# Head of an eight-core kernel for two conditioned attention layers: another order of GpSimd and VectorE work, another place for one lower part, an early table load, row-tiled matmuls ahead of the first transposes

## The chip, the cores and the metric

One Trainium2 chip, eight cores (dies of cores 0 to 3 and 4 to 7). Each core works on 4 of the 32 sequences and exchanges nothing with the others. The metric is the device time of the slowest core in microseconds; three runs of the kernel before gave 203.08, 203.15 and 203.30 us. Each core has TensorE (PE; PEld is its weight load), VectorE (DVE), ScalarE (ACT), GpSimd (POOL) and SyncE (SP), which issues most DMAs.

## The reference, cut to what matters

Two layers run one behind the other on x of 32 x 128 x 512 with a condition of 32 x 1024. The first is linear attention with a softmax over the features of Q and over the time of K, the second softmax attention; both end in FiLM, SiLU, an output projection and a residual.

```python
xn = _layernorm(x, norm_scale, norm_bias)
q = xn @ Wq + bq; k = xn @ Wk + bk; v = xn @ Wv + bv
k = jnp.where(mask, -jnp.inf, k); v = jnp.where(mask, 0.0, v)
q = softmax(q, axis=-1)          # 16 heads of 32
k = softmax(k, axis=2)           # over time
attn = jnp.einsum('bhse,bhsd->bhed', k, v)
y = jnp.einsum('bhtd,bhed->bhte', q, attn)
scale, shift = jnp.split(jax.nn.silu(emb) @ film_emb_W + film_emb_b, 2, axis=-1)
h = _layernorm(y, ...) * (1.0 + scale[:, None, :]) + shift[:, None, :]
x = x + jax.nn.silu(h) @ film_out_W + film_out_b
...
att = jax.nn.softmax(jnp.einsum('bnhl,bmhl->bnmh', q, k) + (1.0 - mask) * -1000000.0, axis=2)
y = jnp.einsum('bnmh,bmhl->bnhl', att, v)
...
```

## The kernel before, in words

The four sequences of a core are two pairs; a pair in a layer is a unit u (0 and 1 in the first layer, 2 and 3 in the second). Each engine has its own program, written out by hand in the order in which it runs, and they meet at semaphores only. So an instruction that waits holds everything behind it on its engine.

All large products are made in three parts for accuracy: an operand is cut into an upper part (`w_hi`, `xT_hi`, fp32r) and the rest (`w_lo`, `xT_lo`), and TensorE adds hi x hi, hi x lo and lo x hi. The upper part of a weight is a cast on ScalarE (`upper`, line 497), the lower part a subtraction, on GpSimd (`lower`, line 402) or on VectorE (`lower_weight`, line 1106), as the list `ON_VECTOR` says.

The weights come as a stream of 32 pieces of 512 KB (`PIECES`) through a ring `raw` of four slots. SyncE issues a piece (`load`, line 312) as soon as the one four places before it has been used: for a weight, when its lower part is formed, for a part of the embedding weights, when TensorE has multiplied it. Pieces 0 to 3 are K's and Q's halves of the first layer, 4 and 5 V's, then eight of the embedding, then O's.

The head (the first 50 us) runs so. SyncE loads x of the first pair in one DMA, pieces 0 and 1, the bias rows, pieces 2 and 3, x of the second pair and the wide rows (1 MB). TensorE keeps busy with 18 products of the identity (`keep_warm`, line 692), turns the normalised x (`turn_x(0)`, line 701), makes 6 more, and goes on with K (`k0`, lines 736, 741, 757), Q (`q0`, lines 715 to 719), V (`v_rows`) and two pieces of the embedding after each (`embed`, line 860), then `turn_x(1)`, `turn_k(0)` (line 789), `turn_q(0)`, `v_times_k` (line 804). VectorE makes the statistics (`x_stats`, 1069), normalises (`x_norm`, 1079), scales half of the turned x (1088), cuts it (`x_parts`, 1095 to 1100), forms the bias rows (`rows_parts`, 1302, and `offsets`, 1295) and Q's lower parts, shifts K and Q by their maxima (`k_shift` 1113 and 1116, `q_shift` 1132 and 1135), and forms the masks (`masks`, 1278 to 1281), which `turn_k(0)` waits for. GpSimd takes the root of the variance (`root`, 369 and 371), forms the second lower part of K, sets `attn`, clears `k_wide` and `q_wide` (`clear_wide`, 407; the second layer reads them), forms V's lower parts, takes `root(1)`, scales K by the inverse of its sums (`k_scale`, 394) and adds a bias to x (`bias_res`, 388).

Of the kernel before, what the change touches and what calls it, by code (L numbers as in the profile page):

```python
# [63 lines left out]
ON_VECTOR = [PLACE["w", 0, KW, 0], PLACE["w", 0, QW, 0], PLACE["w", 0, QW, 1]]  # L64
# [5 lines left out]
WARM_START, WARM_TURNED, WARM_TAIL = 18, 6, 16  # L70

# [27 lines left out]
def build():  # L99
# [14 lines left out]
    with ExitStack() as ctx:  # L114
# [51 lines left out]
        idle = sb("idle", [P, 1])  # L166
        k_wide = sb("k_wide", [P, C, 2, HC, T], F32R)
# [73 lines left out]
        x_in = [sem(f"x_in{p}") for p in range(PAIRS)]  # L241
        ring_in = [sem(f"ring_in{r}") for r in range(RING)]
# [65 lines left out]
        def _(sp):  # L308
# [29 lines left out]
            sp.dma_start(res[:, 0], x_dram[0]).then_inc(x_in[0], 16)  # L338
# [25 lines left out]
        def _(pool):  # L364
# [44 lines left out]
            def v_mask(p, s):  # L409
# [12 lines left out]
                                    base=0, pattern=[[-1, P]], channel_multiplier=1).then_inc(ident_done, 1)  # L422
            nc.gpsimd.memset(cond_pad[:], 0.0).then_inc(zeroed, 1)
# [4 lines left out]
            pool.wait_ge(consts_done, 2)  # L428
            root(0)

            lower(0, KW, 1)
# [4 lines left out]
            pool.wait_ge(attn_cleared, 1 + HC)  # L436
            clear_wide(k_wide[:])
            clear_wide(q_wide[:, 1, 0:2])
            clear_wide(q_wide[:, 1, 2:4])
            lower(0, VW, 0)  # L440
            lower(0, VW, 1)
            root(1)
# [46 lines left out]
        def _(act):  # L489
# [115 lines left out]

            upper(0, KW, 0)
# [81 lines left out]
        def _(pe):  # L688
# [4 lines left out]

            def turn_x(u):
# [16 lines left out]
            def by_rows(out, m, s, lhs_hi, lhs_lo, row=False):  # L711
# [6 lines left out]
                if row:  # L718
                    last = nc.tensor.matmul(out, pick_q[:], rows[:, 0, :], start=False, stop=True)
# [8 lines left out]
            def by_columns(bank, m, f, stop, first_of=None):  # L728
# [5 lines left out]
                for c in range(C):  # L734
                    for w in (w_hi, w_lo):
                        nc.tensor.matmul(out, w[:, m, c, f * P:(f + 1) * P], xT_hi[:, c].rearrange("p s t -> p (s t)"),  # L736
                                         start=(c == 0 and w is w_hi), stop=False)
                if first_of is not None:
                    pe.wait_ge(xlo_done, 2 * first_of + 2)
                for c in range(C):  # L740
                    last = nc.tensor.matmul(out, w_hi[:, m, c, f * P:(f + 1) * P], xT_lo[:, c].rearrange("p s t -> p (s t)"),  # L741
                                            start=False, stop=(stop and c == C - 1))
                return out, last

            def k0(p, h):
                if h == 0:
                    need(pe, qT_done, p)
                if p == 0 and h == 0:
                    weights_ready(pe, 0, KW)
# [11 lines left out]
            def q0(p, s):  # L761
                if p == 0 and s == 0:
                    weights_ready(pe, 0, QW)
                    pe.wait_ge(picks_cleared, 4)
                    pe.wait_ge(rows_done, 2)
# [194 lines left out]
            keep_warm(WARM_START)  # L960
            turn_x(0)
# [98 lines left out]
        def _(dve):  # L1060
            link = chained(dve, chain)

            def x_stats(u):
# [4 lines left out]
                for s in range(2):  # L1068
# [431 lines left out]
```

## Time and profile before

| | |
|---|---|
| median of 3 runs | 203.15 us (203.08 to 203.30) |
| span of the profiled execution, slowest core (2) | 201.1 us |
| spans of the eight cores | 196.7 to 201.1 us |
| TensorE busy | 176.5 us, 88% |
| VectorE busy | 141.8 us, 71% |
| ScalarE busy | 64.5 us, 32% |
| GpSimd busy | 74.6 us, 37% |
| DMA | 23.35 MB, mean 116 GB/s |

The spans leave out what lies before a core's first and after its last instruction, hence the difference to the median. The busy shares are means over stages with different limits. In the first fifth of the span TensorE's share is well below its mean, while the DMA queues are full from about 4 to 20 us; from 36 us on TensorE is nearly always busy. The chain of waits gives TensorE 57%, VectorE 24%, issue 8%, DMA 6%, GpSimd 1% of the span. "Issue" is time in which the engine waited for nothing that the profile shows. A wait is put down to the one that came last by the profile, and an instruction that is held inside its own execution shows as a long duration, not as a wait.

### The profile page before, as it was taken

How to read it: one execution, taken by the hardware profiler on the slowest of the kernel's cores; microseconds unless marked ns; L12 is line 12 of the kernel's file. 1: busy time of each engine (PE TensorE's matmuls, PEld its weight loads, DVE VectorE, ACT ScalarE, POOL GpSimd, SP SyncE). 2: the span in 40 equal slices, each digit the busy share in tenths (PEclk: the TensorE clock that was granted, in tenths of full speed). 3: DMA queues.
4: the chain of work that ended last, by engine and by line, in shares of the span. 5: the costliest groups of instructions: out<-in, count | busy, mean ns of one | idle time of the engine just before them, and what ended most of it. 6: DMA issues, size and time to landing. Idle time of an engine off the chain costs nothing.

```text
span 201.1 us, 3529 instructions; the slowest of 8 cores (196.7 to 201.1 us)
## 1 busy us (share of the span) xinstructions
PE 176.5 (88%) x1128; PEld 145.8 (72%) x1128; DVE 141.8 (71%) x280; ACT 64.5 (32%) x104; POOL 74.6 (37%) x73
## 2 busy tenths in 40 slices
PE   6647809999997888869989799999999999999993
PEld 6647707766896666768949467678999787788971
DVE  4489998896598999877795539842657897223771
ACT  0292141116425137364124100355322410334440
POOL 2259775490091823919890201104614020201100
PEclk9996976999999999999999999999999999999999
DMA  4999056326884060231458995000005093100002
GB/s 98 284 318 337 23 183 236 108 100 209 259 259 114 7 205 1 68 140 46 166 108 226 256 195 161 0 3 0 0 3 104 11 173 83 52 3 0 0 0 104
DMA packets 12331, 23.35 MB, mean 116 GB/s; under 512 B 1173, under 2 KB 7317, under 8 KB 12186
## 3 DMA queue, kind: packets, MB, share of 16 engines
q1 hardware_dynamic: 12024, 23.09, 40.4%
q8 instruction: 9, 0.15, 0.3%
q10 hardware_dynamic: 290, 0.05, 0.2%
q14 instruction: 8, 0.07, 0.1%
HBM read 18.94 MB, written 1.05 MB: 99 GB/s over the span
## 4 chain that ended last, share of the span: by engine, by line
PE 57%; DVE 24%; issue 8%; DMA 6%; POOL 1%; ACT 1%; DVEq 1%; SPq 0%; POOLq 0%; ACTq 0%
PE bank_y L839 4%; PE bank_y L953 4%; DMA raw<-stream 4%; PE bank_t L953 4%; PE bank_t L860 4%; DVE rows_raw L1295 3%; PE bank_a L928 3%; PE bank_a L736 3%; PE bank_a L715 3%; PE bank_b L928 3%; PE bank_b L715 3%; DMA res<-x 3%; DVE yz L1216 2%; DVE xt L1079 2%; PE bank_b L736 2%
## 5 line engine op out<-in xcount | busy, mean ns | idle before, releaser
L402 POOL TENSOR_TENSOR w_lo<-raw,w_hi 128x1024 fp32r<-128x1024 f32 x13 | 32.0, 2477 | 27.5 <-ACT w_hi L497 27.5
L736 PE MATMUL bank_a<-xT_hi,w_hi 128*128 128x256 f32 x64 | 17.2, 300 | 2.8 <-DVE xT_hi L1095 2.8
L497 ACT CAST w_hi<-raw 128x1024 fp32r<-128x1024 f32 x16 | 16.1, 1043 | 7.7 <-PE bank_a L757 4.7
L412 POOL TENSOR_TENSOR v<-v,cols_sb 128x512 f32<-128x512 f32 x4 | 4.5, 1117 | 33.9 <-DVE v L1148 33.9
L736 PE MATMUL bank_a<-xT_hi,w_lo 128*128 128x256 f32 x64 | 16.8, 293 | 0.0
L736 PEld LDWEIGHTS bank_a<-xT_hi,w_hi 128*128 128x128 f32 x64 | 12.7, 199 | 3.1 <-issue 3.1
L692 PE MATMUL bank_a<-ident 128*128 128x128 f32 x80 | 11.9, 318 | 1.9 <-POOL ident L421 1.9
L692 PEld LDWEIGHTS bank_a<-ident 128*128 128x128 f32 x80 | 11.5, 233 | 1.9 <-issue 1.9
L736 PEld LDWEIGHTS bank_a<-xT_hi,w_lo 128*128 128x128 f32 x64 | 12.8, 200 | 0.0
L1216 DVE TENSOR_SCALAR yz<-yz,y_moments,y_rstd 128x512 f32<-128x512 f32 x8 | 10.0, 1248 | 3.6 <-POOL y_rstd L379 3.6
L715 PE MATMUL bank_b<-w_hi,xT_hi 128*128 128x512 f32 x16 | 7.5, 470 | 5.5 <-DVE bias_rows L1302 5.5
L376 POOL TENSOR_TENSOR y_rstd<-y_moments,eps 128x1 f32<-128x1 f32 x8 | 1.9, 239 | 25.6 <-DVE y_moments L1212 25.6
L741 PE MATMUL bank_a<-xT_lo,w_hi 128*128 128x256 f32 x64 | 11.0, 296 | 0.0
L591 ACT ACTIVATE prob<-bank_a,score_off 128x512 f32<-128x512 f32 x8 | 5.5, 688 | 15.9 <-PE bank_a L932 15.7
L1226 DVE TENSOR_SCALAR yz<-bank_y,film 128x128 f32<-128x128 f32 x28 | 9.5, 399 | 1.1 <-PE bank_y L825 1.1
L1201 DVE RECIPROCAL y_sum<-bank_y 128x16 f32<-128x16 f32 (+1 forms) x5 | 1.2, 233 | 12.6 <-PE bank_y L953 12.6
L715 PE MATMUL bank_a<-w_hi,xT_hi 128*128 128x512 f32 x24 | 9.7, 403 | 0.0
L388 POOL TENSOR_TENSOR res<-res,wide_rows 128x1024 f32<-128x1024 f32 x4 | 9.7, 2429 | 0.0
L741 PEld LDWEIGHTS bank_a<-xT_lo,w_hi 128*128 128x128 f32 x64 | 9.4, 203 | 0.3 <-issue 0.2
L860 PE MATMUL bank_t<-raw,cond_pad 128*32 128x512 f32 x64 | 8.3, 603 | 1.3 <-DMA raw<-stream 1.3
L715 PE MATMUL bank_a<-w_lo,xT_hi 128*128 128x512 f32 x24 | 9.4, 392 | 0.0
L715 PEld LDWEIGHTS bank_b<-w_hi,xT_hi 128*128 128x128 f32 x16 | 3.5, 221 | 7.1 <-issue 6.5
(189 smaller groups left out, 477.9 us busy)
## 6 DMA issues: line engine op xcount, KB each, us to landing
raw<-stream SPq DMA_DIRECT2D x32, 512.0 KB, 5.4
q_wide<-qT SPq DMA_DIRECT2D x8, 256.0 KB, 6.5
res<-x SPq DMA_DIRECT2D x2, 512.0 KB, 8.5
wide_rows<-wide SPq DMA_DIRECT2D x1, 1024.0 KB, 14.2
k_wide<-kT SPq DMA_DIRECT2D x8, 128.0 KB, 2.8
out<-res SPq DMA_DIRECT2D x4, 256.0 KB, 2.1
cols_sb<-cols ACTq DMA_DIRECT2D x1, 46.0 KB, 8.7
mask_cols_sb<-mask_cols ACTq DMA_DIRECT2D x1, 2.0 KB, 5.7
```

Of the source, the lines that this page charges most:

```text
L388: nc.gpsimd.tensor_tensor(out=res[:, pair(u)], in0=res[:, pair(u)], in1=wide[:, n:n + 1, :].broadcast_to([P, 2, D]), op=ALU.add).then_inc( ...
L402: nc.gpsimd.tensor_tensor(out=w_lo[:, m, 2 * h:2 * h + 2].rearrange("p c d -> p (c d)"), in0=raw[:, slot_of(i)], in1=w_hi[:, m, 2 * h:2 * ...
L497: nc.scalar.copy(w_hi[:, m, 2 * h:2 * h + 2].rearrange("p c d -> p (c d)"), raw[:, slot_of(i)]).then_inc(w_upper, 1)
L692: nc.tensor.matmul(bank_a[:, 1, 0:P], ident[:], ident[:], start=True, stop=True)
L715: nc.tensor.matmul(out, lhs_hi(c, s), w[:, m, c, :], start=(c == 0 and w is w_hi), stop=False)
L736: nc.tensor.matmul(out, w[:, m, c, f * P:(f + 1) * P], xT_hi[:, c].rearrange("p s t -> p (s t)"), start=(c == 0 and w is w_hi), stop=False)
L741: last = nc.tensor.matmul(out, w_hi[:, m, c, f * P:(f + 1) * P], xT_lo[:, c].rearrange("p s t -> p (s t)"), start=False, stop=(stop and c ...
L860: last = nc.tensor.matmul(bank_t[tile * DH:(tile + 1) * DH, 0], cond_pad[:, k + j, :], raw[:, slot_of(pieces[j]), h * D:(h + 1) * D], star ...
L928: nc.tensor.matmul(bank, kT[:, ks, c, s, :], q_wide[:, qs, c, s].rearrange("p h t -> p (h t)"), start=(k == 0), stop=False)
L953: last = nc.tensor.matmul(bank[:, c // 2, k * V1:(k + WIDE) * V1], prob[:, n % 4, h, :], v1[:, s, c * HC + h:c * HC + h + WIDE, :].rearran ...
L1216: nc.vector.tensor_scalar(yz[:, s], yz[:, s], y_moments[:, s, 0:1], y_rstd[:, s:s + 1], ALU.subtract, ALU.mult).then_inc(y_normed, 1)
L1226: last = nc.vector.tensor_scalar(z[:, s, c], z_bank(u, s, c), film[:, layer(u), 0, c, n:n + 1], film[:, layer(u), 1, c, n:n + 1], ALU.mult ...
```

## The change

On SyncE x of the first pair is loaded in two DMAs, one for each sequence, with a semaphore each. On GpSimd the setting of `attn` goes to the start, `root(0)` follows, the second lower part of K leaves GpSimd for VectorE (between `x_parts(0)` and `rows_parts(1)`), V's lower parts and `root(1)` come next, and the three clears go behind them. Two small memsets are added, of the tensors that the new warming matmuls read. On ScalarE a tanh of one column loads the activation table ahead of the first cast. On TensorE four rounds of twelve small matmuls follow the 18 products: four that read 32 rows each of a cleared fp32r tensor, four that read 32 rows each of a cleared bf16 tensor, four that write 32 partitions each. In K's columns the products with `w_lo` go behind those with `xT_lo` (in all units), so that the wait for K's second lower part lies behind them for the first block; and Q's wait for the bias rows goes to its last product.

```diff
--- before.py
+++ after.py
@@ -61,13 +61,14 @@
           + [("w", 1, OW, h) for h in range(2)])
 PLACE = {piece: i for i, piece in enumerate(PIECES)}
 
-ON_VECTOR = [PLACE["w", 0, KW, 0], PLACE["w", 0, QW, 0], PLACE["w", 0, QW, 1]]
+ON_VECTOR = [PLACE["w", 0, m, h] for m in (KW, QW) for h in range(2)]
 UPPERS = [i for i, x in enumerate(PIECES) if x[0] == "w"]
 ON_POOL = [i for i, x in enumerate(PIECES) if x[0] == "w" and i not in ON_VECTOR]
 
 
 
 WARM_START, WARM_TURNED, WARM_TAIL = 18, 6, 16
+WARM_ROUNDS = 4
 
 
 def layer(u):
@@ -164,6 +165,7 @@
         shift_rows = sb("shift_rows", [P, P], BF16)
         pick = sb("pick", [P, 2 * H], BF16)
         idle = sb("idle", [P, 1])
+        warm_act = sb("warm_act", [P, 1])
         k_wide = sb("k_wide", [P, C, 2, HC, T], F32R)
 
 
@@ -239,6 +241,7 @@
 
 
         x_in = [sem(f"x_in{p}") for p in range(PAIRS)]
+        x_second_in, warm_cleared = sem("x_second_in"), sem("warm_cleared")
         ring_in = [sem(f"ring_in{r}") for r in range(RING)]
         (cols_in, rows_in, mask_cols_in, mask_row_in, wide_in, k_spread_in, q_spread_in, stored) = [
             sem(n) for n in "cols_in rows_in mask_cols_in mask_row_in wide_in k_spread_in q_spread_in stored".split()]
@@ -335,7 +338,8 @@
                     sp.wait_ge(out_read, 2 * u + s + 1)
                     sp.dma_start(out_dram[pair(u)][:, s], res[:, pair(u), s]).then_inc(stored, 16)
 
-            sp.dma_start(res[:, 0], x_dram[0]).then_inc(x_in[0], 16)
+            sp.dma_start(res[:, 0, 0], x_dram[0][:, 0]).then_inc(x_in[0], 16)
+            sp.dma_start(res[:, 0, 1], x_dram[0][:, 1]).then_inc(x_second_in, 16)
             load(0)
             load(1)
             sp.wait_ge(rows_cleared, 1)
@@ -420,26 +424,26 @@
             pool.wait_ge(zeroed, 1)
             nc.gpsimd.affine_select(out=ident[:], in_=ident[:], compare_op=ALU.not_equal, fill=1.0,
                                     base=0, pattern=[[-1, P]], channel_multiplier=1).then_inc(ident_done, 1)
+            nc.gpsimd.memset(u_hi[:, 0, 0, :].bitcast(F32), 0.0).then_inc(warm_cleared, 1)
+            nc.gpsimd.memset(shift_rows[:], 0.0).then_inc(warm_cleared, 1)
             nc.gpsimd.memset(cond_pad[:], 0.0).then_inc(zeroed, 1)
             nc.gpsimd.memset(row_is_lo[:], -1.0).then_inc(zeroed, 1)
             nc.gpsimd.memset(ones[:], 1.0).then_inc(ones_done, 1)
             nc.gpsimd.memset(pick_q[:].bitcast(F32), 0.0).then_inc(picks_cleared, 1)
             nc.gpsimd.memset(pick_off[:].bitcast(F32), 0.0).then_inc(picks_cleared, 1)
-            pool.wait_ge(consts_done, 2)
-            root(0)
-
-            lower(0, KW, 1)
             nc.gpsimd.memset(attn[:], 0.0).then_inc(attn_cleared, 1)
             pool.wait_ge(attn_cleared, 1)
             for j in range(HC):
                 nc.gpsimd.memset(attn[DH * j:DH * j + DH, :, :, j, DH:V1], 1.0).then_inc(attn_cleared, 1)
             pool.wait_ge(attn_cleared, 1 + HC)
+            pool.wait_ge(consts_done, 2)
+            root(0)
+            lower(0, VW, 0)
+            lower(0, VW, 1)
+            root(1)
             clear_wide(k_wide[:])
             clear_wide(q_wide[:, 1, 0:2])
             clear_wide(q_wide[:, 1, 2:4])
-            lower(0, VW, 0)
-            lower(0, VW, 1)
-            root(1)
             k_scale(0, 0)
             k_scale(0, 1)
             bias_res(0)
@@ -603,6 +607,8 @@
             act.dma_start(mask_row[64:65], mask_row_dram).then_inc(mask_row_in, 16)
             act.dma_start(cols[:], cols_dram).then_inc(cols_in, 16)
 
+            act.wait_ge(consts_done, 2)
+            nc.scalar.activation(warm_act[:], eps[:, 0:1], ACT.Tanh)
             upper(0, KW, 0)
             upper(0, KW, 1)
             act.wait_ge(cols_in, 16)
@@ -691,6 +697,16 @@
                 for _ in range(products):
                     nc.tensor.matmul(bank_a[:, 1, 0:P], ident[:], ident[:], start=True, stop=True)
 
+            def keep_warm_tiled(rounds):
+
+                for _ in range(rounds):
+                    for tensor in (u_hi[:, 0, 0, :], shift_rows):
+                        for j in range(HC):
+                            part = slice(DH * j, DH * j + DH)
+                            nc.tensor.matmul(chunk_bank[j][:, 0:P], tensor[part, :], tensor[part, :], start=True, stop=True)
+                    for j in range(HC):
+                        nc.tensor.matmul(bank_t[DH * j:DH * j + DH, 0, 0:P], ident[:, 0:DH], ident[:], start=True, stop=True)
+
             def turn_x(u):
 
                 pe.wait_ge(x_normed, 2 * u + 2)
@@ -716,6 +732,8 @@
                 for c in range(C):
                     last = nc.tensor.matmul(out, lhs_lo(c, s), w_hi[:, m, c, :], start=False, stop=(not row and c == C - 1))
                 if row:
+                    pe.wait_ge(picks_cleared, 4)
+                    pe.wait_ge(rows_done, 2)
                     last = nc.tensor.matmul(out, pick_q[:], rows[:, 0, :], start=False, stop=True)
                 return last
 
@@ -732,13 +750,17 @@
                     pe.wait_ge(xhi_a, first_of + 1)
                     pe.wait_ge(xhi_v, first_of + 1)
                 for c in range(C):
-                    for w in (w_hi, w_lo):
-                        nc.tensor.matmul(out, w[:, m, c, f * P:(f + 1) * P], xT_hi[:, c].rearrange("p s t -> p (s t)"),
-                                         start=(c == 0 and w is w_hi), stop=False)
+                    nc.tensor.matmul(out, w_hi[:, m, c, f * P:(f + 1) * P], xT_hi[:, c].rearrange("p s t -> p (s t)"),
+                                     start=(c == 0), stop=False)
                 if first_of is not None:
                     pe.wait_ge(xlo_done, 2 * first_of + 2)
                 for c in range(C):
-                    last = nc.tensor.matmul(out, w_hi[:, m, c, f * P:(f + 1) * P], xT_lo[:, c].rearrange("p s t -> p (s t)"),
+                    nc.tensor.matmul(out, w_hi[:, m, c, f * P:(f + 1) * P], xT_lo[:, c].rearrange("p s t -> p (s t)"),
+                                     start=False, stop=False)
+                if first_of == 0:
+                    weights_ready(pe, 0, KW)
+                for c in range(C):
+                    last = nc.tensor.matmul(out, w_lo[:, m, c, f * P:(f + 1) * P], xT_hi[:, c].rearrange("p s t -> p (s t)"),
                                             start=False, stop=(stop and c == C - 1))
                 return out, last
 
@@ -746,7 +768,7 @@
                 if h == 0:
                     need(pe, qT_done, p)
                 if p == 0 and h == 0:
-                    weights_ready(pe, 0, KW)
+                    pe.wait_ge(w_upper, UPPERS.index(PLACE["w", 0, KW, 1]) + 1)
                 for f in (2 * h, 2 * h + 1):
                     out, _ = by_columns(bank_a, KW, f, False, p if f == 0 else None)
                     if p == 0 and f == 0:
@@ -761,8 +783,6 @@
             def q0(p, s):
                 if p == 0 and s == 0:
                     weights_ready(pe, 0, QW)
-                    pe.wait_ge(picks_cleared, 4)
-                    pe.wait_ge(rows_done, 2)
                 if p == 1 and s == 0:
                     x_read(1)
                 by_rows(bank_b[:, s], QW, s, x_hi, x_lo, row=True).then_inc(q_done, 1)
@@ -958,6 +978,8 @@
 
             pe.wait_ge(ident_done, 1)
             keep_warm(WARM_START)
+            pe.wait_ge(warm_cleared, 2)
+            keep_warm_tiled(WARM_ROUNDS)
             turn_x(0)
             keep_warm(WARM_TURNED)
             k0(0, 0)
@@ -1066,6 +1088,8 @@
                 else:
                     dve.wait_ge(out_read, 2 * (u - PAIRS) + 2)
                 for s in range(2):
+                    if (u, s) == (0, 1):
+                        dve.wait_ge(x_second_in, 16)
                     nc.vector.bn_stats(stats[:, s, :], res[:, pair(u), s, :]).then_inc(stats_done, 1)
                 dve.wait_ge(stats_done, 2 * u + 2)
                 nc.vector.memset(idle[:], 0.0)
@@ -1324,6 +1348,7 @@
             dve.wait_ge(cols_in, 16)
             x_scale(0)
             x_parts(0)
+            lower_weight(KW, 1)
             rows_parts(1)
             offsets()
             lower_weight(QW, 0)
```

## Rows read from the trace of the kernel before

**Rows 1.** Cores: span and mean granted clock, the two slowest.
```profile
core 2: 201.1 us, clock 0.975
...
core 7: 200.7 us, clock 0.966
```

**Rows 2.** Chain that ended last, in time: start us, us, what.
```profile
29.73 3.75 PE bank_b L715 x8
...
46.96 0.87 PE bank_y L789 x8
...
50.84 1.10 PE bank_y L804 x8
```

**Rows 3.** VectorE's timeline, core 2: start us, us, line, operation, out<-in, count.
```profile
13.65 2.40 DVE L1095 CAST xT_hi<-xt 128x512 fp32r<-128x512 f32 x1
...
17.94 6.50 DVE L1295 TENSOR_SCALAR rows_raw<-rows_raw 1x512 f32<-1x512 f32 x2
24.47 2.36 DVE L1106 TENSOR_TENSOR w_lo<-raw,w_hi 128x1024 fp32r<-128x1024 f32 x2
26.75 2.83 DVE L1302 SCALAR_TENSOR_TENSOR bias_rows<-rows_hi,row_is_lo,rows_raw 128x512 fp32r<-128x512 f32 x1
...
34.73 0.99 DVE L1079 TENSOR_SCALAR xt<-res,moments,rstd 128x512 f32<-128x512 f32 x2
...
42.54 2.23 DVE L1280 TENSOR_TENSOR valid<-valid,none_left 128x4 f32<-128x4 f32 x1
...
48.17 0.43 DVE L1095 CAST xT_hi<-xt 128x512 fp32r<-128x512 f32 x1
...
84.24 2.95 DVE L1079 TENSOR_SCALAR xt<-res,moments,rstd 128x512 f32<-128x512 f32 x2 [0.41 <-POOL rstd L371]
```

**Rows 4.** GpSimd's timeline, core 2, with the same columns.
```profile
12.41 2.45 POOL L402 TENSOR_TENSOR w_lo<-raw,w_hi 128x1024 fp32r<-128x1024 f32 x1 [2.67 <-ACT w_hi L497]
...
16.70 3.52 POOL L407 MEMSET k_wide<- 128x4096 f32 x1
20.14 3.56 POOL L407 MEMSET q_wide<- 128x2048 f32 x2
...
33.10 0.19 POOL L369 TENSOR_TENSOR rstd<-moments,eps 128x2 f32<-128x2 f32 x1 [1.30 <-DVE moments L1073]
33.44 0.70 POOL L371 TENSOR_TENSOR rstd<-rstd,power 128x2 f32<-128x2 f32 x1
...
40.02 4.73 POOL L388 TENSOR_TENSOR res<-res,wide_rows 128x1024 f32<-128x1024 f32 x2
...
84.10 2.35 POOL L402 TENSOR_TENSOR w_lo<-raw,w_hi 128x1024 fp32r<-128x1024 f32 x1
```

**Rows 5.** ScalarE's timeline, core 2: the first two casts of a weight.
```profile
10.27 2.00 ACT L497 CAST w_hi<-raw 128x1024 fp32r<-128x1024 f32 x2
```

**Rows 6.** Stretches, core 2: length, busy of each engine, clock, DMA share, GB/s.
```profile
17.00:20.40 3.40, 3.40 (x18) 3.28 (x17) 3.37 (x3) 0.00 (x0) 3.40 (x2) 0.51 0.88 311
20.40:23.80 3.40, 3.40 (x30) 3.40 (x30) 3.40 (x1) 0.00 (x0) 3.31 (x2) 0.99 0.05 20
...
30.70:34.10 3.40, 3.40 (x9) 2.64 (x8) 3.07 (x9) 0.63 (x1) 1.96 (x3) 0.50 0.77 276
```

**Rows 7.** DMA view, 0 to 40 us: busy tenths of each us.
```profile
DMA  0056889999999989999930000008878859500069
```

**Rows 8.** Line 312 in core 2, the issue of piece 4 and its landing.
```profile
L312 SPq DMA_DIRECT2D raw<-stream x1: 328/328/328, 12.7 to 12.7; - x1
...
DMA to landing us min/median/max: 7.8/7.8/7.8
```

**Rows 9.** The same for core 7: SyncE's timeline, then the landing.
```profile
12.14 0.33 SPq L312 DMA_DIRECT2D raw<-stream  x1
...
DMA to landing us min/median/max: 9.3/9.3/9.3
```

**Rows 10.** VectorE's timeline, core 7.
```profile
34.57 0.99 DVE L1079 TENSOR_SCALAR xt<-res,moments,rstd 128x512 f32<-128x512 f32 x2
```

## The prediction

> **What bounds the kernel now.** I read the spans of the cores first, since the time is that of the slowest: core 2 with 201.1 us, core 7 close behind [rows 1]. The profiled execution is judged by its span; the median of the runs, 203.15 us, lies 2.05 us above it, and I carry that difference unchanged. TensorE is busy most of the span, so I looked in the chain of waits for the places where it isn't the link. In the head the chain runs through VectorE, and the first product of Q starts only at 29.73 [rows 2]. The timeline of VectorE shows why: two instructions on 1x512 elements (`offsets()`) take 6.50 us, a cast of 128x512 takes 2.40 us where the same line later takes 0.43, and the last part of the bias rows takes 2.83 us [rows 3]. The first two lie beside dense runs of GpSimd: the cast beside `lower(0, KW, 1)` and the memset of `attn` that follows it, the offsets beside the three clears, which run from 16.70 to 20.14 + 3.56 = 23.70; VectorE is through both offsets at 24.44 [rows 3, 4]. So in this kernel a VectorE `tensor_scalar` or cast whose operands all lie in SBUF waits while GpSimd works, and it didn't get in between two memsets. Later `masks()` waits in the same way for `bias_res`: 2.23 us for 128x4 elements [rows 3, 4].
>
> **What the change takes off the head.** The table load goes ahead of the data, and x arrives in two halves, so that its first `bn_stats` can lie under the second half. The clears are no longer beside `x_parts(0)` and `offsets()`: the cast goes from 2.40 to 0.43 us, the offsets from 6.50 to about 0.9 (24.44 less the end of the clears, 23.70, bounds it from the row). `lower(0, KW, 1)` on VectorE adds half of the 2.36 us that two halves take [rows 3, 4]. From this I get, in core 2, normalised x from 9.4, its lower parts at 14.7, K's second lower half at 16.0, offsets at 17.5, Q's lower halves at 19.9, bias rows at 20.6. TensorE starts K at about 13.5; 52 products, 30 of which take 3.4 us at the full clock [rows 6], and the wait for K's lower part end at about 21.4, and Q starts there and not at 29.73. The edit thus gives TensorE 8.3 us in this place. The matmuls for warming (four rounds of twelve) put between 0 and some 2.5 us ahead of the turning of x: 0 where x comes late, 2.5 if each of the 48 takes half the time of a full product's 0.11 us [rows 6]; I take 0 on the path, since the next part shows a slack of 2.9 us behind it. `attn`'s memsets move into time in which GpSimd waits for the statistics, and cost nothing.
>
> **Where the 8.3 us go.** What is late next is GpSimd. Its order is now: `root(0)`, V's two lower halves, `root(1)`, then the three clears, then `k_scale`. V's first half is piece 4 of the stream. It is issued at 12.71 and takes 7.8 us, because the queues are full from 4 to 20 us [rows 7, 8]; so it lands at 20.5 whatever the engines do. From there: cast on ScalarE 1.0 (half of 2.00 [rows 5]) to 21.5; two lower halves at 2.35 to 2.45 to 26.4; `root(1)`, from 33.10 to 33.44 + 0.70 before, 1.04, to 27.5; the clears, 7.0, to 34.5 [rows 4]. VectorE comes to `x_norm(1)` at about 28: the statistics of the second pair are done at 23.6 (2.9 us before GpSimd asks for them), the small product for the condition waits for V's lower halves until 26.5, `k_shift(0, 1)` ends at 28.0. It is then a `tensor_scalar` from SBUF to SBUF beside clears that began at 27.5. The nearest rows are the offsets, held until the clears ended, and `x_norm(2)`, which begins 0.14 us behind a GpSimd `lower` and takes 2.95 instead of the 0.99 us of `x_norm(1)` [rows 3, 4]. So I take it to be held until 34.5 and to end at 34.5 + 0.3 + 0.5 = 35.3, where before it ended at 34.73 + 0.99 = 35.7. Everything behind it on VectorE (`k_sums`, `q_shift`, `masks`, `v_read_out`) and, through `k_inv`, on GpSimd (`k_scale`, `bias_res`) moves by these 0.4 us only, since it is one chain in both kernels. What stays of the gain is TensorE's slack behind that chain: `turn_k(0)` began at 46.96 although `masks()` was done at 42.54 + 2.23 = 44.77, because TensorE had come late out of Q. Now it can follow at once, which gives 2.1 us more [rows 2, 3]. Core 2 gains 2.5 us up to the products of `v_times_k` (before at 50.84).
>
> In core 7 piece 4 is issued at 12.14 and takes 9.3 us, so it lands at 21.4, 0.9 us later, and `x_norm(1)`, which ended at 34.57 + 0.99 = 35.6 there, would end at 36.2, 0.6 later than before [rows 9, 10]. This core gains 2.1 - 0.6 = 1.5 us: 200.7 - 1.5 = 199.2 against 201.1 - 2.5 = 198.6 in core 2. Core 7 sets the end, and the kernel gains 201.1 - 199.2 = 1.9 us before the clock is counted. After that point the chain of before hangs together (each transfer is issued when TensorE has used a slot), so the shift carries to the end.
>
> **The clock.** TensorE will be done with V at about 38, turns x at 40 for 0.9 us, and then stands until 44.5: nearly 7 us with hardly any work. Before, it stood until 29.73, and the granted clock was 0.50 from 30.70 to 34.10; after a thin stretch ahead of 17 it was 0.51 from 17.0 to 20.4, that is 1.2 of 2.4 GHz [rows 2, 6]. The low part of 30.7 to 34.1 reaches 4.4 us past the return of the work. If the clock falls before 44.5, up to 4.2 us of the chain (turning K and Q, two parts of the embedding, `v_times_k`) run at half speed and lose 2.1 us; if it doesn't fall, or the low part lies in the pause, nothing. The low stretches of before are either gone or lie in slack now, and give nothing back. Between 0 and 2.1 I take the middle, 1.05, since nothing in the rows says at which point of the pause the clock falls. Sum: 203.15 - 1.9 + 1.05 = 202.3 us.
>
> **Rivals.** (1) GpSimd gives the way free after each memset. The offsets speak against it; for it `masks()`, which came in between the two `tensor_tensor` of `bias_res` [rows 3, 4]. `x_norm(1)`'s first half then runs at 31.0, the second at 33.3, it ends at 33.8 and not 35.3, and the clears are pushed to 35.6, in time for `k_scale`. That gives 1.5 us more, and the pause of TensorE is shorter: about 200.2 us. The Trainium skill (SBUF — State Buffer, "Practical consequences") says that VectorE and GpSimd share a pair of ports, that whoever issues first has it for one whole instruction, and that the other blocks. By it the offsets should have got in where the first clear ends, and the trace doesn't agree: they ended at 24.44, behind all three.
> (2) `x_norm(1)` isn't held at all. Then K's sums and Q's shift go on, and `turn_k` is free from 38.5 instead of 46.96: 8 us, less what core 7 lacks, about 195.5 us. The 6.50 us of the offsets speaks against it.
> (3) Slower: the clock is low over the whole dense stretch from 44.5 to 49.8 in the core that ends last. It then costs 2.7 us and not 1.05, and 203.15 - 1.9 + 2.7 = 203.95. It decides from a price of 1.9 us on, that is 3.8 us at the low clock; the rows show 3.4 us at a stretch. Against it: the turning of x at 40 lies in the pause. A later landing of piece 4, since x now takes two issues ahead of it, adds 0 to 0.4 us.
> (4) Only waits move: TensorE comes as late to `turn_k` as before, because the condition waits for GpSimd until 26.5 and holds Q's second product. No gain, 203.1. Against it: the 46.1 - 34.9 = 11.2 us of work from there end at 38.
>
> **How the numbers follow.** Forecast 0.52, (1) 0.13, (2) 0.05, (3) 0.25, (4) 0.05. The forecast's own range is 201.2 (no price of the clock) to 203.3 (2.1 us). The range of 8 in 10 reaches from 199.9, below rival (1), to 204.1, for (3) with part of a later landing; only (2) and tails lie outside. A measurement of this kernel tells 0.2%, 0.4 us, from no change. Faster by more: 0.37 of the forecast's 0.52, with (1) and (2): 0.55. Within: 0.13 of the forecast and (4): 0.18. Slower: (3) and the 0.02 left of the forecast: 0.27.
>
> **What would show each step.** Offsets of about 0.42 us each and the cast at 0.43. Q's first product at 21 to 22. Piece 4's cast at 20.5 to 21.5, clears from about 27.5 to 34.5 and beside them an `x_norm(1)` of 6 to 7 us. `masks()` again waiting for `bias_res` until about 44.4, `turn_k` right behind it. TensorE idle from 38 to 44.5, and a clock of 0.5 behind that or not. The forecast is wrong if the clears end elsewhere, if `x_norm(1)` comes through early, or if another wait holds `turn_k`.

## The result, and the profile after

The changed kernel takes 205.73 us (median of 4 runs, 204.45 to 206.46), the kernel before 203.12 us beside it. The ratio is 1.0132, with a 95% interval of 1.0087 to 1.0176: 1.3% slower, 2.6 us, where 202.3 us, range 199.9 to 204.1, was forecast. The profiled execution took 206.46 us and is the slowest of the four, so the gaps below are given for all cores and not for the slowest alone; they still come from one execution of each kernel. In some executions of any kernel two or more cores are granted only about 0.84 of the clock and the time is some 13 us longer; they are left out of the ratios on which an argument below rests, but not of the medians.

The cores of the changed kernel (span, granted clock), to be read beside [rows 1]:

```profile
core 2: 204.9 us, clock 0.964
core 3: 203.3 us, clock 0.964
core 4: 200.3 us, clock 0.979
core 5: 202.6 us, clock 0.965
...
core 7: 200.6 us, clock 0.983
```

VectorE's timeline of core 2, the same instructions as in [rows 3]: start, duration, line, operation.

```profile
13.04 0.43 DVE L1119 CAST xT_hi<-xt 128x512 fp32r<-128x512 f32 x1
...
16.54 0.87 DVE L1319 TENSOR_SCALAR rows_raw<-rows_raw 1x512 f32<-1x512 f32 x2
17.44 2.36 DVE L1130 TENSOR_TENSOR w_lo<-raw,w_hi 128x1024 fp32r<-128x1024 f32 x2
19.72 0.74 DVE L1326 SCALAR_TENSOR_TENSOR bias_rows<-rows_hi,row_is_lo,rows_raw 128x512 fp32r<-128x512 f32 x1
...
25.51 2.20 DVE L1313 TENSOR_SCALAR cond_pad<-cond_t 128x32 f32<-128x32 f32 x1
...
29.02 7.35 DVE L1103 TENSOR_SCALAR xt<-res,moments,rstd 128x512 f32<-128x512 f32 x2
...
43.15 2.19 DVE L1304 TENSOR_TENSOR valid<-valid,none_left 128x4 f32<-128x4 f32 x1
...
92.03 2.85 DVE L1124 TENSOR_TENSOR xT_lo<-xt,xT_hi 128x512 fp32r<-128x512 f32 x1
```

GpSimd's timeline of core 2, beside [rows 4]:

```profile
22.96 4.71 POOL L406 TENSOR_TENSOR w_lo<-raw,w_hi 128x1024 fp32r<-128x1024 f32 x2 [14.34 <-ACT w_hi L501]
...
28.61 3.53 POOL L411 MEMSET k_wide<- 128x4096 f32 x1
32.07 3.56 POOL L411 MEMSET q_wide<- 128x2048 f32 x2
...
91.93 5.19 POOL L406 TENSOR_TENSOR w_lo<-raw,w_hi 128x1024 fp32r<-128x1024 f32 x2 [4.88 <-ACT w_hi L501]
```

TensorE's timeline of core 2, with the idle time ahead of a row and what ended it in brackets:

```profile
22.84 0.39 PE L731 MATMUL bank_b<-w_hi,xT_hi 128*128 128x512 f32 x1
...
45.48 1.94 PE L809 MATMUL bank_y<-ident,k_exp 128*128 128x128 f32 x8 [3.34 <-DVE valid L1304]
...
87.93 1.94 PE L717 MATMUL bank_b<-ident,xt 128*128 128x128 f32 x8 [2.29 <-DVE xt L1103]
```

The stretches of core 2 that answer to [rows 6], with the same columns:

```profile
41.00:44.40 3.40, 1.06 (x8) 0.86 (x8) 3.19 (x3) 2.27 (x4) 3.40 (x2) 0.85 0.00 0
44.40:47.80 3.40, 2.32 (x12) 1.77 (x16) 3.30 (x7) 0.28 (x1) 0.92 (x1) 0.50 0.00 0
47.80:51.20 3.40, 3.40 (x24) 1.48 (x16) 1.44 (x3) 1.31 (x3) 0.00 (x0) 0.64 0.00 0
...
87.60:91.00 3.40, 3.07 (x15) 3.10 (x16) 1.18 (x3) 1.80 (x4) 0.00 (x0) 0.53 0.47 159
```

The first rows are what the change was to bring: the cast takes 0.43 and not 2.40 us, both offsets 0.87 and not 6.50, and Q begins at 22.84 and not at 29.73. Then comes the bill. `x_norm(1)` begins at 29.02, beside the clears, which began at 28.61, and takes 7.35 us; the last clear ends at 32.07 + 3.56 = 35.63 and `x_norm(1)` at 36.37, where before it ended at 35.72. `masks()` is done at 45.34 and was at 44.77, and TensorE has stood ahead of `turn_k(0)` for 3.34 us and goes on at 1.2 of 2.4 GHz.

Seven of the eight cores show the same hold, with a first half of 6.9 us. Core 5 doesn't: its first half is through at 28.21 + 5.14 = 33.35, just behind the second clear (31.26 + 1.81 = 33.07), and the second half is then held by the third. Core 5, VectorE and GpSimd:

```profile
28.21 5.14 DVE L1103 TENSOR_SCALAR xt<-res,moments,rstd 128x512 f32<-128x512 f32 x1
...
33.27 2.10 DVE L1103 TENSOR_SCALAR xt<-res,moments,rstd 128x512 f32<-128x512 f32 x1
```

```profile
31.26 1.81 POOL L411 MEMSET q_wide<- 128x2048 f32 x1
```

So a VectorE instruction can get in between two memsets; it did so once here, and not behind the first clear. It gained nothing by it, as the third clear held the other half until 35.37.

To see where the time comes from in all cores, here are the means over the eight cores of the start (or end) of six VectorE instructions, read from both timelines.

| VectorE, mean of 8 cores, us | before | changed | later by |
|---|---|---|---|
| end of the masks' `tensor_tensor` | 44.03 | 45.06 | 1.03 |
| first copy into `attn`, unit 0 | 51.41 | 51.94 | 0.53 |
| statistics of unit 2 | 79.78 | 80.48 | 0.70 |
| first copy into `attn`, unit 1 | 89.69 | 91.44 | 1.75 |
| first `y_sum` of unit 1 | 94.30 | 96.67 | 2.37 |
| end of the last instruction | 196.41 | 198.83 | 2.42 |

So the head, after which the prediction's sum stopped, is 0.5 us late, and 1.7 us more (2.37 - 0.70) arise between 80 and 97 us: 1.05 up to `attn`'s copies and 0.62 behind them. There the diff touches only the order of K's products.

### The profile page after: what moved, and what is told of

It is laid out like the page before. It is cut to its first block, busy times and chain, and to the rows that moved or that the text cites. A ratio compares the mean times of both kernels' runs of the same rounds, so it can differ in the third digit from the quotient of the medians.

```text
span 204.9 us, 3671 instructions; the slowest of 8 cores (198.9 to 204.9 us)
## 1 busy us (share of the span) xinstructions
PE 180.7 (88%) x1192; PEld 148.3 (72%) x1192; DVE 145.7 (71%) x281; ACT 65.1 (32%) x105; POOL 71.9 (35%) x74
## 3 DMA queue, kind: packets, MB, share of 16 engines
HBM read 18.94 MB, written 1.05 MB: 98 GB/s over the span
## 4 chain that ended last, share of the span: by engine, by line
PE 52%; DVE 30%; issue 9%; DMA 3%; ACT 2%; POOL 1%; DVEq 1%; SPq 0%; POOLq 0%; ACTq 0%
DVE xt L1103 5%; PE bank_a L698 5%; PE bank_y L859 4%; PE bank_y L973 4%; PE bank_t L973 4%; DMA raw<-stream 3%; PE bank_a L948 3%; PE bank_t L880 3%; PE bank_b L948 3%; DVE yz L1240 2%; PE bank_y L864 2%; PE bank_t L731 2%; PE bank_a L758 2%; DVE xT_lo L1124 1%; PE bank_a L763 1%
## 5 line engine op out<-in xcount | busy, mean ns | idle before, releaser
L406 POOL TENSOR_TENSOR w_lo<-raw,w_hi 128x1024 fp32r<-128x1024 f32 x12 | 29.2, 2440 | 36.6 <-ACT w_hi L501 36.6
L1103 DVE TENSOR_SCALAR xt<-res,moments,rstd 128x512 f32<-128x512 f32 x8 | 12.3, 1576 | 1.4 <-POOL rstd L375 1.4
L698 PE MATMUL bank_a<-ident 128*128 128x128 f32 x80 | 11.4, 309 | 1.9 <-POOL ident L425 1.9
L880 PE MATMUL bank_t<-raw,cond_pad 128*32 128x512 f32 x64 | 9.2, 659 | 3.1 <-DVE cond_pad L1313 2.1
L753 PE MATMUL bank_a<-xT_hi,w_hi 128*128 128x256 f32 x64 | 11.2, 299 | 0.4 <-DVE xT_hi L1119 0.4
L763 PE MATMUL bank_a<-xT_hi,w_lo 128*128 128x256 f32 x64 | 11.0, 298 | 0.4 <-DVE w_lo L1130 0.4
L1225 DVE RECIPROCAL y_sum<-bank_y 128x16 f32<-128x16 f32 (+1 forms) x5 | 1.2, 236 | 12.5 <-PE bank_y L973 12.5
L763 PEld LDWEIGHTS bank_a<-xT_hi,w_lo 128*128 128x128 f32 x64 | 9.5, 206 | 0.6 <-issue 0.6
L753 PEld LDWEIGHTS bank_a<-xT_hi,w_hi 128*128 128x128 f32 x64 | 9.2, 200 | 0.6 <-issue 0.6
L973 PE MATMUL bank_y<-v,prob 128*128 128x99 f32 x64 | 8.7, 279 | 0.0
```

The costliest lines, as they stand in the source:

```text
L406: nc.gpsimd.tensor_tensor(out=w_lo[:, m, 2 * h:2 * h + 2].rearrange("p c d -> p (c d)"), in0=raw[:, slot_of(i)], in1=w_hi[:, m, 2 * h:2 * ...
L698: nc.tensor.matmul(bank_a[:, 1, 0:P], ident[:], ident[:], start=True, stop=True)
L753: nc.tensor.matmul(out, w_hi[:, m, c, f * P:(f + 1) * P], xT_hi[:, c].rearrange("p s t -> p (s t)"), start=(c == 0), stop=False)
L763: last = nc.tensor.matmul(out, w_lo[:, m, c, f * P:(f + 1) * P], xT_hi[:, c].rearrange("p s t -> p (s t)"), start=False, stop=(stop and c ...
L880: last = nc.tensor.matmul(bank_t[tile * DH:(tile + 1) * DH, 0], cond_pad[:, k + j, :], raw[:, slot_of(pieces[j]), h * D:(h + 1) * D], star ...
L973: last = nc.tensor.matmul(bank[:, c // 2, k * V1:(k + WIDE) * V1], prob[:, n % 4, h, :], v1[:, s, c * HC + h:c * HC + h + WIDE, :].rearran ...
```

## The experiments

Each was timed beside the kernel before. The main theory: the clears hold `x_norm(1)` and so take back the head's gain, and three things of TensorE add to it: a clock that falls in the pause ahead of `turn_k(0)`, one that falls in the pause ahead of `turn_x(2)`, and K's new order. The rival for the head was the late landing of piece 4, for the rest that these falls cost nothing.

**Clears in another place.**

```diff
@@ changed kernel, GpSimd
             pool.wait_ge(consts_done, 2)
             root(0)
+            pool.wait_ge(offsets_formed, 2)
+            clear_wide(k_wide[:])
+            clear_wide(q_wide[:, 1, 0:2])
+            clear_wide(q_wide[:, 1, 2:4])
             lower(0, VW, 0)
             lower(0, VW, 1)
             root(1)
-            clear_wide(k_wide[:])
-            clear_wide(q_wide[:, 1, 0:2])
-            clear_wide(q_wide[:, 1, 2:4])
```

> The changed kernel, but GpSimd waits for both offsets and makes its three clears there, ahead of V's lower parts, and not behind root(1). Theory: in the changed kernel x_norm(1) takes 6.9 us because it stands beside the clears, and that alone keeps the 8 us that the head had gained from getting through. Then x_norm(1) takes 1.0 us here, masks() ends near 40 and not 45, turn_k(0) begins near 40, TensorE has no pause of 6 us in which its clock falls, and the time is 6 to 8 us under that of the changed kernel: 198 to 200 us. Rival: the head is late because piece 4 lands at 21.7 and V's lower parts and root(1) stand behind it. Then the clears' place is of no matter, masks() still ends at 44 to 46, and the time is 205 to 206 us.

Measured: 200.29 us (198.86 to 201.64), ratio to the kernel before 0.9846 (0.9804 to 0.9889). GpSimd and VectorE of its slowest core:

```profile
18.20 3.53 POOL L411 MEMSET k_wide<- 128x4096 f32 x1 [10.30 <-DVE rows_raw L1320]
21.66 3.58 POOL L411 MEMSET q_wide<- 128x2048 f32 x2
25.18 4.74 POOL L406 TENSOR_TENSOR w_lo<-raw,w_hi 128x1024 fp32r<-128x1024 f32 x2
```

```profile
31.02 1.00 DVE L1104 TENSOR_SCALAR xt<-res,moments,rstd 128x512 f32<-128x512 f32 x2 [4.93 <-POOL rstd L375]
...
38.83 2.23 DVE L1305 TENSOR_TENSOR valid<-valid,none_left 128x4 f32<-128x4 f32 x1
```

The same instruction takes 1.00 us, although `root(1)` ends later than in the changed kernel. The masks are done between 40.2 and 41.3 us in all cores (44.4 to 46.3 in the changed kernel), and `turn_k(0)` follows at once, at 41.21. The time fell by 5.4 us against the changed kernel's 205.73. The hold is shown and the rival about piece 4 falls: V's lower parts were even 2 us later here. The forecast of 198 to 200 us was missed by 0.3, because four of the eight cores (0, 3, 6, 7) still took 12.5 to 12.9 us, and not 9.9, from the statistics of unit 2 to `attn`'s copies.

**The one line alone, in the kernel before.**

```diff
@@ kernel before, GpSimd
             pool.wait_ge(attn_cleared, 1 + HC)
+            pool.wait_ge(offsets_formed, 2)
             clear_wide(k_wide[:])
```

> The kernel before with one line more: GpSimd waits for both offsets ahead of the three clears; nothing else of the change is in it. Theory: the clears held the offsets for 6 us in the kernel before as they hold x_norm(1) in the changed one, and a place beside neither is all that is wanted. The offsets take 0.9 us, the clears end near 26, V's lower parts near 31, x_norm(1) starts near 32 (34.7 before), turn_k(0) near 42 (46.96 before), and the time is 4 to 5 us below that of before, 198 to 199.5 us. Rival: the rest of the change (K's lower part on VectorE, early table load, x in halves) is needed for it, and this gains under 1 us.

Measured: 199.59 us (199.06 to 200.85), ratio 0.9817 (0.9773 to 0.9861). Its slowest core, VectorE:

```profile
11.86 3.40 DVE L1096 CAST xT_hi<-xt 128x512 fp32r<-128x512 f32 x1
...
17.15 0.87 DVE L1296 TENSOR_SCALAR rows_raw<-rows_raw 1x512 f32<-1x512 f32 x2
...
30.96 1.00 DVE L1080 TENSOR_SCALAR xt<-res,moments,rstd 128x512 f32<-128x512 f32 x2 [4.65 <-POOL rstd L371]
```

As the theory expected, and without a line of the change. The cast of x is still held, for 3.40 us, beside K's lower part and `attn`'s memset on GpSimd, and the time is no worse for it than in the experiment ahead: what sets the head is where the clears stand. In seven of the eight cores the stretch from the statistics of unit 2 to `attn`'s copies took 9.9 us, in core 3 it took 12.8.

**The pause ahead of `turn_k(0)` filled.**

```diff
@@ changed kernel, TensorE (fill makes products of the identity into the second half of a bank)
+            fill(bank_y, 8)
             turn_x(1)
+            fill(bank_y, 14)
             turn_k(0)
```

> The changed kernel with 8 products of the identity ahead of turn_x(1) and 14 behind it, in the pause of TensorE between 39 and 45.4 us. Theory: the low clock at 43 to 50 us, which 7 of 8 cores of the changed kernel show, costs 2.1 to 2.4 us of the chain from turn_k(0) to v_times_k. Then those cores stay at the full clock there, the stretch from the end of masks() to the first attn copy falls from 6.4 to 7.6 us to about 5, and the time by some 2 us to 203.5 to 204.5. Rival: the low clock lies in slack, since VectorE or a transfer is late anyway. Then nothing changes, 205.7 us.

Measured: 204.09 us (ratio 1.0039, 1.0007 to 1.0071). Two of its twelve runs had a die at about 0.83; without them the median is 203.86 us, 1.9 us less than the changed kernel. Core 0:

```profile
44.40:47.80 3.40, 3.17 (x29) 1.97 (x32) 3.30 (x9) 1.26 (x2) 0.13 (x1) 1.00 0.00 0
```

The clock stays full where it was 0.50, and in none of the eight cores does it fall between 40 and 52 us. Five cores go from the masks to `attn`'s copies in 5.4 us, the others in 5.6 to 6.4; without the edit seven of eight took 6.8 to 7.6. The low clock of this pause lay on the path. The fill isn't free, though: in cores 2 and 6 its 14 products ended at 46.4 and 46.2 us, 1.2 us behind the masks (45.1 and 45.0), and `attn`'s copies came 0.9 us later than in the five cores. And five of the eight cores now took 12.9 us from the statistics of unit 2 to `attn`'s copies, three in the changed kernel.

**The pause ahead of `turn_x(2)` filled.**

```diff
@@ changed kernel, TensorE
             turn_q(1)
+            fill(bank_t, 10)
             turn_x(2)
```

> The changed kernel with 10 products of the identity ahead of turn_x(2), in the pause of 2.3 us at about 85 us. Theory: in three cores (2, 3, 5) the clock fell in this pause and the turning of x and v_times_k ran at half speed; the last subtraction of x_parts(2) then met V's lower parts on GpSimd and took 2.85 instead of 0.69 us. Together that is 3 us, and it made these cores the slowest. Then no core has a low stretch between 84 and 98 us, the stretch from the statistics of unit 2 to attn's copies is 9.9 us in all cores (it was up to 12.9), and the time is 203 to 203.8 us. Rival: a fall of the clock there is in the kernel before too (3 cores) and costs it nothing, so the 2.6 us come from elsewhere and the time stays at 205 to 206.

> The same kernel as e4_fill_before_third_x, whose runs all stood at a clock of 0.84 on both dies and so told nothing of the time. Expectations as there: with the pause at 85 us filled, 203 to 203.8 us if the falls of the clock there make the changed kernel's slowest cores, 205 to 206 us if not.

Measured: medians of 216.26 and 216.53 us, which say nothing of the edit: in every one of these 14 runs between two and eight cores stood at a granted clock of about 0.84, so only the others can be read. In the profiled run of the second set they are cores 0 to 3:

```profile
core 0: 199.8 us, clock 0.983
core 1: 198.6 us, clock 0.983
core 2: 201.2 us, clock 0.974
core 3: 198.9 us, clock 0.983
core 4: 212.5 us, clock 0.844
```

Its stretches show no fall of the clock at the place (core 2):

```profile
87.00:91.00 4.00, 3.93 (x35) 3.63 (x33) 2.57 (x6) 2.04 (x5) 0.32 (x1) 1.00 0.40 132
```

and its four cores take 9.9 us from the statistics to `attn`'s copies, all of them; in the changed kernel three of eight took 12.7 to 12.9. Over the undisturbed cores of both sets the mean span is 199.6 us (40 cores) against 201.2 in the changed kernel (32 cores). That speaks for the theory, on spans and not on the time of the kernel. Why this kernel runs at 0.84, and others with the same ten products don't, stays open.

**The same in the kernel before.** The edit is the same, ahead of `turn_x(2)`.

> The kernel before with 10 products of the identity ahead of turn_x(2). Theory: in the kernel before three of eight cores show a low clock at 86 to 92 us too, but it set in behind the turning of x and cost at most 0.3 us, so filling this pause gives little: 202.5 to 203.1 us. Rival: it costs the kernel before as much as the changed one, on average, and filling it gives 1 to 2 us.

Measured: 202.61 us, ratio 0.9966 (0.994 to 0.9992): 0.4 to 0.7 us, a little, as expected; the mean span of all its cores is 0.55 us below that of the kernel before (198.96 and 199.51 us). So the same pause costs the kernel before less than it costs the changed one.

**K's old order.**

```diff
@@ changed kernel, by_columns
+                if first_of != 0:
+                    for c in range(C):
+                        for w in (w_hi, w_lo):
+                            nc.tensor.matmul(out, w[...], xT_hi[...], start=(c == 0 and w is w_hi), stop=False)
+                    if first_of is not None:
+                        pe.wait_ge(xlo_done, 2 * first_of + 2)
+                    for c in range(C):
+                        last = nc.tensor.matmul(out, w_hi[...], xT_lo[...], start=False, stop=(stop and c == C - 1))
+                    return out, last
```

> The changed kernel, with the products of K's columns in the order of before in all blocks but the very first one. Theory: the new order puts the wait for x's lower parts behind four products and not behind eight, which costs 0.46 us where K follows at once on x_parts (the stretch from attn's copies to the next y_sum went from 4.22 to 4.68 us in cores with an undisturbed clock). Then that stretch is 4.2 us again and the time falls by 0.5 us to 205.2. Rival: the order is free; the 0.46 us comes from V's lower parts on GpSimd being later; 4.68 and 205.7 us stay.

Measured: 215.49 us, again with four to eight cores at about 0.84 in every run, so the time is not to be used. The stretch can be read in core 7, which had a clock of 0.983. The changed kernel's core 7, then this one's:

```profile
90.60 2.40 DVE L1181 COPY attn<-bank_y 32x128 f32<-32x128 f32 x8
...
95.30 0.25 DVE L1225 RECIPROCAL y_sum<-bank_y 128x16 f32<-128x16 f32 x1
```

```profile
89.79 2.41 DVE L1192 COPY attn<-bank_y 32x128 f32<-32x128 f32 x8
...
94.02 0.25 DVE L1236 RECIPROCAL y_sum<-bank_y 128x16 f32<-128x16 f32 x1
```

95.30 - 90.60 = 4.70 us became 94.02 - 89.79 = 4.23 us. The reverse edit, the new order (but in the first block) in the kernel before:

> The kernel before with the changed order of K's products (those with the lower part of x second) in all blocks but the very first. Theory: TensorE waits for x's lower parts with four products done and not eight, the stretch from attn's copies to y_sum becomes 4.7 us where it was 4.2, and the time grows by 0.3 to 0.6 us. Rival: no difference.

Measured: 203.54 us, ratio 1.0013 (0.9978 to 1.0047), which can't tell 0.5 us from nothing. The stretch is 4.7 us in seven cores and 5.3 in one; in the kernel before it is 4.2 us in five cores and 5.1 to 5.4 in three. Core 2:

```profile
88.60 2.41 DVE L1170 COPY attn<-bank_y 32x128 f32<-32x128 f32 x8
...
93.28 0.25 DVE L1214 RECIPROCAL y_sum<-bank_y 128x16 f32<-128x16 f32 x1
```

So a local cost of 0.46 to 0.48 us is shown in both directions. That it arrives whole at the end isn't: over all cores of all undisturbed runs the mean span grew by 0.2 us only (199.97 against 199.80).

This run shows one thing more. Cores 1 and 5 took 12.9 and 12.4 us from the statistics of unit 2 to `attn`'s copies, which no core of the kernel before did. With the new order and no fill ahead of `turn_x(2)` such a stretch of over 12 us stands in 14 of 32 profiled cores (3 of the changed kernel, 4 with its clears moved, 5 with its first pause filled, 2 here), with the old order in 1 of 16 (none before, 1 with the clears moved). K's order may thus also be what makes the fall of the clock ahead of `turn_x(2)` frequent. With one profile of each kernel that is a hint and not shown.

**All of TensorE's items at once, the clears left where the change has them.** The edits of e2, e3 and e4 together.

> The changed kernel with its clears where they are, but both pauses of TensorE filled (8 and 14 products about turn_x(1), 10 ahead of turn_x(2)) and the old order of K's products. Theory: it is slower than before by a head that is up to 1.9 us late, by the clock after the pause at 40 to 45, by the falls at 86 and by K's order, and the last three are gone here. Then it is at or a little below before: 201.3 to 202.8 us. Rival: another cause is left out of that list, and it stays at 204 us.

Measured: 201.83 us, ratio 0.992 (0.9894 to 0.9947). From the changed kernel's 205.73 that is 3.9 us, more than the whole loss of 2.6. The list is long enough, but it isn't an exact account of the loss, since filling a pause also helps the kernel before (0.4 to 0.7 us at `turn_x(2)`). No core has a low clock at 40 to 50 or at 80 to 98 us, and every core takes 9.9 and 4.2 us in the two stretches. The masks are still done at 44.4 to 45.8 us only. In cores 0, 4 and 6 the fill itself held `turn_k(0)`: in core 4 its products kept `turn_k(0)` until 47.91, 2.1 us behind the masks.

**The parts put together.** First the changed kernel with the clears moved, K's old order and the filled pause ahead of `turn_x(2)`.

> The changed kernel with three edits: clears behind the offsets, the old order of K's products but in the first block, 10 products ahead of turn_x(2). With only the clears moved the time was 200.3 us, and four of eight cores still had the long stretch of 12.5 to 12.9 us from the statistics of unit 2 to attn's copies. Theory: the parts add up. The slowest core loses 3 us less there and 0.5 us less in K, and the time is 196.5 to 198 us. Rival: a fall of the clock only moves on to the next pause, and the time stays near 200.

Measured: 197.56 us (197.23 to 198.21), ratio 0.972 (0.9684 to 0.9756), the lowest median of all, 5.5 us below the kernel before and 8.2 below the changed one.

```profile
core 0: 193.3 us, clock 0.997
...
core 2: 195.8 us, clock 0.974
core 3: 192.3 us, clock 1.000
...
core 6: 192.1 us, clock 1.000
```

That is 2.7 us less than with the clears moved alone. Then the same without the edit to K's order:

> e6_clears_k_order_fill without its edit to K's order, that is the changed kernel with the clears behind the offsets and 10 products ahead of turn_x(2). Theory: the new order costs 0.46 us where K follows x_parts(2), and perhaps the same in another unit: attn's copies to y_sum takes 4.7 us and not 4.2, and the time is 198.0 to 198.5 against 197.56 us. Rival: the order is free, 197.6 us, and all of e6 beyond the clears comes from the filled pause.

Measured: 197.84 us (ratio 0.9748, 0.9701 to 0.9795), a little below its expectation of 198.0 to 198.5; the stretch is 4.7 and not 4.2 us in all cores, but 0.28 us between two medians whose intervals overlap decide nothing. And the kernel before with the two edits and nothing of the change:

> The kernel before with the clears behind the offsets and 10 products ahead of turn_x(2); nothing of the change is in it. It differs from e6_clears_k_order_fill by what is left of the change: K's lower part on VectorE, early table load, x in halves, tiled products, V's lower parts and attn's memsets in the new order. Theory: once the clears stand beside nothing, piece 4 and the masks set the head in both, and the rest of the change is worth 0 to 0.5 us: 197.6 to 198.2 us. Rival: the rest gives 1 to 2 us, and this takes 198.6 to 199.6 us.

Measured: 197.64 us (ratio 0.9734, 0.9685 to 0.9782), the same as with the change, within the 1 us that the intervals leave. K's lower part on VectorE, the early table load, x in halves and the tiled products are thus, taken together, worth nothing that these runs can tell, once the clears stand behind the offsets.

## Why the prediction was wrong

Point by point, by its own steps.

- **What the change takes off the head: right.** Offsets 0.87 us (0.9 forecast), cast 0.43, Q at 22.84 (21.4). K began as forecast (13.62, 13.5), so the 1.4 us of difference arose within K, where the granted clock was 0.53 from 16 to 19.6. The tiled products took 2.8 us, from 7.98 to the turning of x at 10.74 (0 to 2.5 forecast). Both lay in slack, as written.
- **Where it goes: right in kind.** `x_norm(1)` was held beside the clears (6 to 7 us forecast, 7.35 seen), `masks()` again waited for `bias_res`, `turn_k(0)` followed it. Moving the clears shows it.
- **Piece 4 "lands at 20.5 whatever the engines do": this term failed.** It was issued earlier, at 11.44, and took 10.3 us, so it landed at 21.7, with ScalarE's cast at 21.77. The end of the clears moved from the forecast 34.5 to 35.63 and core 2, which was to gain 0.4 us at `x_norm(1)`, lost 0.65. Over eight cores the masks are 1.03 us later than before, where the sum had core 2 0.4 us earlier and core 7 0.6 later. Core 7, which was to set the end, went the other way: its piece 4 landed at 20.8 and not at 21.4, and its masks were done 0.13 us earlier than before (44.48, 44.61). That x now takes two issues, 0.45 us more ahead of the stream, may be a part of it; it wasn't tried.

```profile
L315 SPq DMA_DIRECT2D raw<-stream x1: 328/328/328, 11.4 to 11.4; - x1
...
DMA to landing us min/median/max: 10.3/10.3/10.3
```

- **The slack of 2.1 us: right as a size, and taken by the clock.** With a full clock a core needs 5.42 us from the masks to `attn`'s copies; before it was 7.38 us in the mean, so 1.96 us were to be had. The changed kernel needs 6.88: the clock took 1.46 of them. The sum had 1.05, the middle of 0 and 2.1; seven of eight cores had the fall. Rival (3), the low clock as the thing that decides, was the right neighbour but was given 0.25.
- **"So the shift carries to the end": this step failed, and it is the large one.** From 0.53 us in the mean at the first copies the kernel goes to 2.42 at the end, 1.89 us that the sum had at nothing. I hadn't costed K's new order in the other units, where there is no lower part of a weight to wait for: 0.46 us, since TensorE now reaches the wait for x's lower parts with four products done and not eight. And I took the pause ahead of `turn_x(2)` as in the kernel before. There the eight products of the turning took 1.06 us, 1.38 in one core; in cores 2, 3 and 5 of the changed kernel the clock fell earlier against the turning (1.94, 1.77 and 1.69 us), `x_parts(2)` came later and its last subtraction met V's lower parts on GpSimd (`L1124`, 2.85 and not 0.69 us), in all three, and the copies came 2.8 to 3.0 us late. Filling that pause gave the kernel before 0.4 us and the changed kernel's cores 1.6 us. Why the changed kernel is hit more often isn't settled; the two long stretches that the new order alone brought into the kernel before point at K's order.
- **The largest number in the prediction, 8.3 us for TensorE, was never a gain,** and the prediction said so. What it missed is that the same finding turned round was a kernel 3.4 us faster: it had named the held offsets as the bound and the clears as the cause, and one wait in the right place gives 199.59 us.

Rivals (1) and (2), an early `x_norm(1)`, are refuted by 7.16 to 7.35 us in all eight cores. Core 5 alone shows a piece of rival (1): its first half got in behind the second clear, and the end came no earlier. By the rule of the Trainium skill that rival (1) names (SBUF — State Buffer, "Practical consequences"), as it was read there, the first half should have come in behind the first clear, near 32.1 in core 2. The trace doesn't agree in any core. Rival (4) is refuted as well: TensorE was done with V at 39.2 and waited.

## What to carry to other kernels

Moving work off a stalled engine moves the stall: before the edit, follow each moved instruction of GpSimd through its new neighbours on VectorE. For memsets, look for a place beside PSUM reads, reductions and two-input subtractions, which the memsets here didn't hold: with the clears moved, K's maximum took 0.68 us beside them and Q's two lower parts 2.36. Subtractions of GpSimd are another case: beside them a two-input VectorE subtraction took 2.85 and not 0.69 us. A pause of TensorE has two prices, its length and the half clock behind it, so a wait that is shortened into several pauses can come out even. A few idle products in a pause took the low clock away, and the two fills gave 1.9 and 1.6 us; too many stand in the way of the work that the pause waits for, 0.9 to 1.9 us in five cores here. And an order of products changed for the sake of one block is better changed in that block alone.

## What the runs showed that I had not expected

- A dense run of three GpSimd memsets held a VectorE `tensor_scalar` through all of them, in all eight cores before (6.04 us) and in seven of the changed kernel (6.9 us in the first half of `x_norm(1)`); in one core it got in ahead of the third. Two `tensor_tensor` of GpSimd let VectorE in between them.
- Low stretches of the granted clock lasted 3.4 us or twice that, at about 0.5. A core's mean clock and span change from run to run of one kernel (core 6 of the changed kernel: 198.9 us at 0.974, 204.1 us at 0.958). With 10 small products ahead of `turn_x(2)` no core that could be read took more than 9.9 us from the statistics of unit 2 to `attn`'s copies.
- Two of the eleven kernels tried had cores at a granted clock of about 0.84 in all of their 21 executions, the kernel before in 5 of 57. They differ from kernels that hadn't by ten small products or by the order of others.
- A VectorE cast of 3.40 us near the start of the chain cost nothing that can be seen, and four edits of a change together gave nothing that can be told, once the clears were out of the way: 197.64 us without them, 197.56 with them.
